# The last normalisation, rectification and residual sum of a two-network graph kernel, given to other engines

**Profiler page.** The page is one execution under the profiler, slowest core; times in us unless marked ns, Lnnn a source line. Parts: engine busy times, 40 slices in busy tenths (PEclk is TensorE's granted clock), DMA queues, the critical chain, the costliest instruction groups (busy, mean ns, idle before and its releaser), DMA issues.

```text
span 1748.0 us, 37398 instructions
## 1 busy us (share of the span) xinstructions
PE 1721.0 (98%) x11776; PEld 1709.8 (98%) x11776; DVE 1435.3 (82%) x3939; ACT 1023.0 (59%) x2158; POOL 734.9 (42%) x933
## 2 busy tenths in 40 slices
PE   7999999999999999999999999999999999999996
PEld 7999999999999999999999999999999999999996
DVE  6888888888888888888878888888888888888886
ACT  5565555556555655565655566656565655656564
POOL 4655566555656555668712221222212122211222
PEclk9999999999999999999999999999999999999998
DMA  5110111111111101121222101222011220212210
GB/s 203 44 59 30 60 48 60 42 32 58 51 57 53 49 30 60 51 97 43 72 64 64 61 29 45 66 63 66 24 50 61 66 63 24 66 45 66 63 42 19
DMA packets 82103, 98.16 MB, mean 56 GB/s; under 512 B 5152, under 2 KB 80416, under 8 KB 82080
## 3 DMA queue, kind: packets, MB, share of 16 engines
q1 hardware_dynamic: 82080, 97.87, 17.5%
HBM read 72.69 MB, written 25.17 MB: 56 GB/s over the span
## 4 chain that ended last, share of the span: by engine, by line
PE 96%; POOL 1%; ACT 1%; DVE 1%; issue 1%; DMA 1%; SPq 0%; ACTq 0%; DVEq 0%; POOLq 0%
PE n_ps_w L71 11%; PE n_ps_w L81 11%; PE n_ps_w L76 11%; PE n_ps_wh L71 8%; PE n_ps_wh L76 8%; PE n_ps_wh L1030 8%; PE n_ps_ctx L76 4%; PE n_ps_ctx L81 4%; PE n_ps_lin L76 4%; PE n_ps_lin L81 4%; PE n_ps_lin L71 4%; PE n_ps_ctx L71 4%; PE n_ps_u L1051 3%; PE n_ps_u L1052 3%; PE n_ps_u L357 3%; PE n_ps_u L1053 3%
## 5 line engine op out<-in xcount | busy, mean ns | idle before, releaser
L548 POOL TENSOR_TENSOR n_proj_lo<-n_proj,n_proj_hi 128x384 fp32r<-128x384 f32 x256 | 260.7, 1021 | 62.0 <-ACT n_proj_hi L471 61.8
L1215 POOL TENSOR_TENSOR n_c_sigma<-n_c_var,n_half 128x2 f32<-128x2 f32 x64 | 44.5, 695 | 566.3 <-DVE n_c_var L1317 566.3
L71 PE MATMUL n_ps_w<-n_w_hi,hT_halves 128*128 128x384 f32 x1152 | 271.6, 343 | 1.2 <-ACT n_ident_r L533 1.2
L81 PE MATMUL n_ps_w<-n_w_lo,hT_halves 128*128 128x384 f32 x1152 | 262.7, 335 | 0.0
L76 PE MATMUL n_ps_w<-n_w_hi,hT_halves 128*128 128x384 f32 x1152 | 262.6, 335 | 0.0
L471 ACT ACTIVATE n_proj_hi<-n_proj 128x384 fp32r<-128x384 f32 x256 | 133.0, 519 | 165.8 <-DVE n_proj L732 164.7
L732 DVE TENSOR_TENSOR n_proj<-n_ps_w,row 128x384 f32<-128x384 f32 x256 | 142.1, 555 | 83.4 <-PE n_ps_w L81 78.4
L76 PEld LDWEIGHTS n_ps_w<-n_w_hi,hT_halves 128*128 128x128 f32 x1152 | 206.1, 188 | 0.0
L81 PEld LDWEIGHTS n_ps_w<-n_w_lo,hT_halves 128*128 128x128 f32 x1152 | 206.0, 188 | 0.0
L71 PEld LDWEIGHTS n_ps_w<-n_w_hi,hT_halves 128*128 128x128 f32 x1152 | 194.9, 189 | 1.5 <-ACT n_ident_r L533 1.5
L1151 ACT ACTIVATE n_wh_hi<-n_ps_wh 128x512 fp32r<-128x512 f32 x192 | 113.4, 591 | 95.5 <-PE n_ps_wh L1030 95.2
(11 more groups left out here) (144 smaller groups left out, 4790.2 us busy)
## 6 DMA issues: line engine op xcount, KB each, us to landing
x_in<-x SPq DMA_DIRECT2D x64, 384.0 KB, 4.3
x_res<-x SPq DMA_DIRECT2D x64, 384.0 KB, 3.6
x<-x_out SPq DMA_DIRECT2D x32, 384.0 KB, 2.8
out<-x_out SPq DMA_DIRECT2D x32, 384.0 KB, 2.8
adj_in<-adj SPq DMA_DIRECT2D x64, 128.0 KB, 3.9
n_w_raw<-weights SPq DMA_DIRECT2D x9, 576.0 KB, 6.5
adjT<-adj_t SPq DMA_DIRECT2D x32, 128.0 KB, 2.5
row<-rows SPq DMA_DIRECT2D x12, 192.0 KB, 8.4
```

Of the source, the lines that this page charges most:

```text
L71: pe.matmul(out, a_hi, b_hi, start=(i == 0), stop=False)
L81: last = pe.matmul(out, a_hi, b_lo, start=False, stop=(i == len(pairs) - 1))
L548: pool.tensor_tensor(proj_lo[:, b, m], proj[:, b, m], proj_hi[:, b, m].bitcast(F32), ALU.subtract).then_inc(proj_lo_ready, 1)
```

**Old kernel.**

| | before |
|---|---|
| median of 3 runs | 1749.73 us (1749.31 to 1750.05) |
| the profiled execution: time, span | 1749.79 us, 1748.0 us |
| PE busy | 1721.0 us (98% of the span) |
| DVE busy | 1435.3 us (82%) |
| ACT busy | 1023.0 us (59%) |
| POOL busy | 734.9 us (42%) |
| chain that ended last | PE 96%, POOL 1%, ACT 1%, DVE 1%, issue 1%, DMA 1% |

**Computes.**

```python
def _layer_norm(z, a, b, eps=0.001):
    mu = jnp.mean(z, axis=-1, keepdims=True)
    sigma = jnp.std(z, axis=-1, keepdims=True, ddof=1)
    return (z - mu) / (sigma + eps) * a + b
...
    for l in range(L):
        ...
        delta_exp_u = jnp.exp(u) * adj
        attention = delta_exp_u / (jnp.sum(delta_exp_u, axis=2, keepdims=True) + 1e-10)
        h_lin = jnp.einsum('bsh,oh->bso', h, W_lin[l]) + b_lin[l]
        ctx = jnp.matmul(attention, h_lin)
        h = jax.nn.relu(_layer_norm(ctx, ln_a[l], ln_b[l]))
    return h
...
x = x + _L1_gnn_ref(...)
```

**Change tried.** In the last iteration alone, the ends of the last two groups are made in another way. For the last group (stream 1), VectorE makes everything from the subtraction of the mean to the residual sum, in three scalar_tensor_tensor instructions for each graph: (ctx - mean) * scale, then * rstd + shift, then max(0) + residual. The first of the three for both graphs stands ahead of the wait for POOL's standard deviation. ScalarE's normalisation and POOL's scaling and shifting of that group are left out, and so is VectorE's computation of c_shift. Each graph is stored by a DMA of its own as soon as it is summed. For the group ahead of it (stream 0), which VectorE rectified and summed during the last step, ScalarE now rectifies (graph 0 ahead of the last step's exponential, graph 1 behind its `linear_high`) and POOL adds the residual.

```diff
--- before.py
+++ after.py
@@ -921,6 +921,7 @@
         x_rstd_ready, x_shift_ready = sem("x_rstd_ready"), sem("x_shift_ready")
         res_loaded = [sem(f"res_loaded{s}") for s in range(STREAMS)]
         scaled_ready, shifted_done, sum_ready = sem("scaled_ready"), sem("shifted_done"), sem("sum_ready")
+        positive_ready, centred, normed, final_sum = sem("positive_ready"), sem("centred"), sem("normed"), sem("final_sum")
         wait_carried = sem("wait_carried")
 
 
@@ -990,11 +991,13 @@
                 sp.wait_ge(sum_ready, b_summed)
                 store_out(it, 1)
                 load_res(it + 1, 1)
-            for s in range(STREAMS):
-                sp.wait_ge(sum_ready, after_group(iters - 1, s, G, G))
-                store_out(iters - 1, s)
-            for s in range(STREAMS):
-                sp.wait_ge(out_stored[s], 16 * (iters + 1))
+            sp.wait_ge(sum_ready, after_group(iters - 1, 0, G, G))
+            store_out(iters - 1, 0)
+            for b in range(G):
+                sp.wait_ge(final_sum, b + 1)
+                sp.dma_start(out_g[out_g.shape[0] - 1][:, b, :], x_out[1][:, b, :]).then_inc(out_stored[1], 16)
+            sp.wait_ge(out_stored[0], 16 * (iters + 1))
+            sp.wait_ge(out_stored[1], 16 * (iters + 2))
 
         def tensor(pe):
             def transpose_o(it, k):
@@ -1168,13 +1171,22 @@
                 act.activation(ctx_o[k % STREAMS][:, b, :], ps_ctx[:, b, 0:D], ACT.Copy,
                                scale=inv_den[:, b:b + 1]).then_inc(ctx_done, 1)
 
+            def positive_part(b):
+
+                act.wait_ge(shifted_done, after_group(iters - 1, 0, G, b + 1))
+                act.activation(x_out[0][:, b, :], x_out[0][:, b, :], ACT.Relu).then_inc(positive_ready, 1)
+
             def step(it, k, final=False):
                 last, last_two = final and k == 3, final and k >= 2
+                if last:
+                    positive_part(0)
                 act.wait_ge(uT_ready, after(it, k, 1, 1))
                 act.activation(prob[:], uT[:], ACT.Exp, scale=SCALE).then_inc(exp_done, 1)
                 act.wait_ge(dT_ready, after(it, k, 1, 1))
                 act.activation(dT_hi[:], dT[:], ACT.Copy).then_inc(dT_hi_ready, 1)
                 linear_high(it, k, 1)
+                if last:
+                    positive_part(1)
                 if not last:
                     factor_high(it, k + 1, 0)
                 for b in range(G):
@@ -1183,7 +1195,8 @@
                     factor_high(it, k + 1, 1)
                 if k in (2, 3) and not final:
                     x_normalise(it, k)
-                c_normalise(it, k)
+                if not last:
+                    c_normalise(it, k)
                 if not last:
                     factor_high(it, k + 1, 2)
                 if not last_two:
@@ -1230,13 +1243,22 @@
                     pool.tensor_tensor(x_out[s][:, b, :], x_out[s][:, b, :], row[:, ROW_LN2 + 1, :], ALU.add
                                        ).then_inc(shifted_done, 1)
 
+            def last_but_one_sum():
+                pool.wait_ge(res_loaded[0], loads_until(iters - 1, 0))
+                for b in range(G):
+                    pool.wait_ge(positive_ready, b + 1)
+                    pool.tensor_tensor(x_out[0][:, b, :], x_out[0][:, b, :], x_res[0][:, b, :], ALU.add
+                                       ).then_inc(sum_ready, 1)
+
             def step(it, k, final=False):
                 sigma(it, k)
                 if k in (1, 2) and not final:
                     x_power(it, k + 1)
-                if k in (2, 3):
+                if k in (2, 3) and not (final and k == 3):
                     res_scale(it, k)
                     res_shift(it, k)
+                if k == 2 and final:
+                    last_but_one_sum()
 
             pool.memset(half[:], 0.5).then_inc(half_ready, 1)
             pool.memset(lin_hi[:, :, ONE:ONE + 1].bitcast(F32), 1.0).then_inc(ones_ready, 1)
@@ -1398,6 +1420,27 @@
                                              in1=x_res[1][:, b, :], op0=ALU.max, op1=ALU.add
                                              ).then_inc(last_summed, 1)
 
+            def finish_last():
+
+                x, scale, shift = x_out[1], row[:, ROW_LN2, :], row[:, ROW_LN2 + 1, :]
+                dve.wait_ge(out_stored[1], 16 * (iters - 1) + 16)
+                for b in range(G):
+                    dve.scalar_tensor_tensor(out=x[:, b, :], in0=ctx_o[1][:, b, :], scalar=c_mv[:, b, 0:1], in1=scale,
+                                             op0=ALU.subtract, op1=ALU.mult).then_inc(centred, 1)
+                dve.wait_ge(c_sigma_ready, after(iters - 1, 3, 1, 1))
+                dve.tensor_scalar(c_sigma_eps[:], c_sigma[:], SIGMA_EPS, None, ALU.add).then_inc(c_sigma_eps_done, 1)
+                dve.wait_ge(c_sigma_eps_done, after(iters - 1, 3, 1, 1))
+                dve.reciprocal(c_rstd[:], c_sigma_eps[:]).then_inc(c_rstd_done, 1)
+                dve.wait_ge(c_rstd_done, after(iters - 1, 3, 1, 1))
+                dve.wait_ge(res_loaded[1], loads_until(iters - 1, 1))
+                dve.wait_ge(centred, G)
+                for b in range(G):
+                    dve.scalar_tensor_tensor(out=x[:, b, :], in0=x[:, b, :], scalar=c_rstd[:, b:b + 1], in1=shift,
+                                             op0=ALU.mult, op1=ALU.add).then_inc(normed, 1)
+                    dve.wait_ge(normed, b + 1)
+                    dve.scalar_tensor_tensor(out=x[:, b, :], in0=x[:, b, :], scalar=0.0, in1=x_res[1][:, b, :],
+                                             op0=ALU.max, op1=ALU.add).then_inc(final_sum, 1)
+
             def step(it, k, final=False, opening=False):
                 last = final and k == 3
                 if (k + 1) % STEPS >= STREAMS:
@@ -1423,6 +1466,9 @@
                 context_stats(it, k)
                 if not last:
                     factor_low(it, k + 1, 1)
+                if last:
+                    finish_last()
+                    return
                 context_shift(it, k)
                 if opening:
                     last_residual()
@@ -1454,7 +1500,6 @@
                     step(it, k)
             for k in (1, 2, 3):
                 step(iters - 1, k, final=True)
-            residual(iters - 1, 3)
 
         return Program(sync, tensor, scalar, gpsimd, vector)
 
```

**Predicted.** TensorE was taken to bound the span, the change acting on a serial chain behind its last matmul: 1749.73 us less 4.2 us (3.7 chain, up to 0.5 store) plus 0.5 us gives 1746.0 us, range 1745.1 to 1747.4 us.

**After the run.** About level: a run takes 0.19% less time than it did.

| | before | after |
|---|---|---|
| median | 1750.07 us (18 runs, 1749.31 to 1750.68) | 1746.77 us (18 runs, 1745.60 to 1747.74) |
| the profiled execution: time, span | 1749.79 us, 1748.0 us | 1745.60 us, 1743.8 us |
| PE busy | 1721.0 us | 1721.3 us |
| DVE busy | 1435.3 us | 1436.4 us |
| ACT busy | 1023.0 us | 1022.6 us |

The ratio is 0.9981, 95% interval 0.9975 to 0.9988. The kernel is 3.3 us faster (by the interval 2.1 to 4.4 us), or 0.19%, just inside the 0.2% that the forecast took as its bound.

A forecast was written before the change was run, and what follows sets the result against it.

The forecast's parts named there:

- the 0.2% that the forecast took as its bound: Whole kernel: bound at 1746.2 us; chance 0.58 of faster by more, 0.39 within 0.2%, 0.03 slower.
- The main cause: Behind the last matmul: ACT and POOL leave the serial chain, last sum ends about 1741.3 instead of 1745.05 us, 3.7 us earlier.
- the new piece: Reciprocal to last sum: from near 1739.05 us, four more VectorE operations of 0.52 to 0.56 us end at about 1741.3 us.
- The smaller last store: Behind the last sum: the last store carries half the bytes, saving up to 0.5 us more.
- The cost of POOL's new sums: Last step: POOL's sum of graph 0, from about 1731.9 us beside VectorE's masking, gives back 0.5 us.
- The second sum: POOL's second new sum meets mostly small operations; nothing was taken for it.
- The standard deviation beside the centring: Ahead of the reciprocal: centring starts beside POOL's standard deviation, ends about 1738.65 us, 0.3 us behind it.
- The way to the other side: Not faster by 0.2%: new POOL sums and standard deviation cost 0.74 us each, store no sooner; gain 1.5 us, 1748.2 us.

**Why the prediction was nearly right, and where its sum was off.**

The forecast was 1746.0 us in a range of 1745.1 to 1747.4 us, and the kernel took 1746.77 us, 0.19% less than before. The larger chance was put on more than 0.2%, which it missed by a hair. The mechanism of the main gain held; the cost of the work moved to POOL was sized too small and tied to the wrong instruction. Of the 0.77 us between forecast and result, 0.34 us are the starting point alone: the forecast set out from the median of three runs, 1749.73 us, and 18 runs gave 1750.07 us. The terms were these.

**The main cause: a serial chain of three engines behind the last matmul became four VectorE operations.** This step was right. From the ready reciprocal standard deviation to the end of the last sum, the traces show 6.33 us before (ScalarE's normalisation, four POOL operations of about 0.97 us, VectorE's sum) and 2.37 us after, a gain of 3.96 us. With the last group finished and stored as before, and the rest of the change kept, the kernel took 1750.97 us, 4.2 us more than the changed one, of which the traces put 3.65 us ahead of the last sum's end and 0.64 us in the store. The forecast had 2.25 us for the new piece. The two normalising operations took 0.61 to 0.62 us, where 0.52 to 0.56 us had been forecast from the old sums, and each sum started 0.65 to 0.66 us behind the operation that it waits for. The normalising operations read their scalar from a tile, where the sums have a constant; whether that is the reason was not tried. That this tile was written just ahead cannot be the reason: the second one ran over 1 us behind the reciprocal and took 0.61 us too.

**The smaller last store.** Right, and a little too small: 0.5 us at most was forecast, from the 1.0 us that the data of both graphs filled the queues. The stretch behind the last sum went from 2.96 to 2.34 us, and with a single store put back it was 2.98 us again and the kernel 0.65 us slower (1747.42 us). Half the bytes land in 1.9 us and all of them in 2.5 us, so most of the store's time stayed when its bytes were halved.

**The cost of POOL's new sums: the step that failed in its size.** 0.5 us was taken for the first of them; it cost 0.72 us. The forecast put it beside VectorE's masking of the scores, but that had ended (1731.04 us) before POOL's sum of graph 0 began at 1731.26 us. The sum ran until 1732.46 us, and what it met was `n_lin_lo`, the low half of a split operand, which VectorE makes next: it fell due at 1731.60 us and ended only 0.41 us behind POOL's sum (1.35 us as recorded, against 546 to 564 ns in all 128 instances before). Behind it in VectorE's order stands dT, the masked exponential, which the last context product and the statistics wait for. The exponential itself was ready at 1732.05 us, but dT started at 1732.80 us, so 0.72 us reached the end. With POOL's sums made to wait until VectorE had made its last `n_lin_lo`, and all else the same, `n_lin_lo` took 0.55 us, the variance was ready 0.71 us sooner behind the masking's start, and the kernel took 1745.74 us. With this part of the change alone and the last group finished as before, the kernel took 1750.97 us against 1750.05 before: its profile ends 0.73 us later, counted from the last masking (by the medians alone the loss is not resolved). The price could be read in the profile before: the first of VectorE's last two sums had taken 1.26 us beside POOL's shift, 0.7 us more than the second one's 0.55. The forecast took 0.5 us instead and gave no reason for it. The times point the same way: before the change POOL's shifts end at 1731.93 us, so one more operation of 0.97 us ends at 1732.90 us, and `n_lin_lo` fell due at 1732.21 us, an estimated 0.69 us ahead of that.

The second sum was priced at nothing, and that was right: it ran from 1734.72 to 1735.75 us, beside the end of the second `n_lin_lo` (which had started first and took its usual 0.56 us) and small operations, and was over before the statistics began at 1735.90 us. In the kernel with the sums made later they did run beside the statistics, which took 1.10 us against 1.09 before.

The Trainium skill, "SBUF — State Buffer", section "Who interferes with whom", has this rule: a VectorE instruction with two SBUF inputs contends with a GpSimd instruction that reads SBUF, and whichever issues second is blocked in full. The traces agree: `n_lin_lo` (both inputs in SBUF), second to issue, ended 0.41 us behind POOL's sum, and the masking of the scores (0.69 us beside POOL's shifts, with one input in PSUM) and the statistics (one input, 1.10 us beside the later sums) lost nothing.

**The standard deviation beside the centring.** The forecast let POOL's instruction for the standard deviation run undisturbed and VectorE's centring, started beside it, end 0.3 us behind it, with the reciprocal ready 1.52 us behind the variance; measured 1.48 us. The sum was right, the picture was not: POOL's instruction took 1.00 us instead of 0.70 and ended at 1738.69 us, just as the centring did (1738.66 us). VectorE does not come to the next operation before its centring is done in any case, so the longer POOL instruction costs next to nothing by itself. With the centring moved behind it, POOL was back at 0.70 us, and yet the way from the variance to the last sum grew from 3.85 to 4.69 us: starting the two together gained 0.84 us, although one delays the other. (The median was 0.5 us higher, 1747.26 us.)

**The way to the other side.** As the strongest way to a smaller gain, the forecast named three collisions of 0.74 us each (POOL's two new sums and its standard deviation) and a store that lands no sooner. One collision came in full (0.72 us), one not at all, one hidden behind the centring, and the store did land sooner.

**What is left.** The forecast's gains and losses come to 3.7 us, the marks of the traces to 3.56 us, the medians to 3.3 us with an interval of 2.1 to 4.4 us. Between the last two nothing can be told apart. That the forecast's total comes so near is in part luck: the store was priced 0.12 us too low and the collision 0.22 us too low, and the two errors lie against each other. The profiled execution of the changed kernel looks better (4.19 us less than the profiled one of before) because it came to the last step 0.64 us sooner, ahead of anything that was changed; a mark upstream of the change takes that out.

**What to carry to other kernels.**

At a program's end nothing hides a hand-over: when the last tile passes through three engines, count every hand-over and every operation of the slower engine, and give the whole rest to the one engine that does it in the fewest operations, with a store for each part as it becomes ready. Work that is put on POOL meanwhile is free only if no VectorE instruction with two inputs in SBUF falls due while it runs; look up such instructions by name in the timeline and price one that does with the rest of POOL's instruction (here 0.86 us from when `n_lin_lo` fell due, of which 0.72 us reached the end), or hold POOL back with one wait, worth 0.7 us here by the trace. To relieve an engine of work that is off the chain gains nothing by itself, as the run with that part alone showed, and may cost what it disturbs elsewhere; whether that work would have come onto the chain once VectorE finished the last group was not run.

**What the runs showed of the hardware.**

- The delay runs both ways and goes by who is first. VectorE's two-input operation waited for POOL's sum (1.35 instead of 0.56 us). POOL's standard deviation, which works on 128x2 elements, came behind VectorE's centring and took 1.00 instead of 0.70 us, and 0.70 again when the centring came later. So a POOL instruction of hardly any data is drawn in as well. The added 0.30 us are about the rest of the first of the two centring operations, not of both, and these lost nothing: 0.61 us each, with POOL beside them or without.
- A wait within VectorE costs little at this size (scalar_tensor_tensor of 128x384). Each of the last two sums waits for the normalising operation before it and started 0.66 and 0.65 us behind that one's start (1739.12 to 1739.78, 1740.25 to 1740.90 us); between them, where nothing is waited for, it was 0.47 us. Two centring operations, which take 0.61 us each as the normalising ones do and wait for nothing in between, were 0.53 us apart (1.14 us for both), so the wait is worth about 0.12 us by this estimate.
